# Down weights centred, squared sums by ScalarE, subtractions moved to GpSimd, and a new order of the work

## The diff under test

The sum over the columns of each row of the down weights is taken out once the weights are rounded (`centre_down`), so the down product has mean zero and the last norm takes no mean off: ScalarE sums its squares, and one VectorE operation scales it and adds the residual. For the norm ahead of the feed-forward part, the mean is that of the input tile, since the attention part that is added has mean zero; ScalarE sums those squares too. The last subtraction of FP4 rounding (`m - x`) goes from VectorE to GpSimd for tiles 0 to 2 and stays on VectorE for tile 3; for the weights it was on GpSimd before as well. The input's moments are taken in steps of two tiles instead of steps of a group. `residual` goes later in GpSimd's order, `ones` and other steps take other places in `PLAN`, and the `busy` matmuls go from 54 in 18 steps to 31 in 7.

```diff
-    moments=(9.55, 21.62, 27.79, 29.84, 33.27),
+    moments=(9.37, 10.6, 11.81, 26.71, 29.65, 31.22, 32.81, 34.04, 36.24, 38.1),
...
-    residual=(22.26, 25.24, 26.0, 26.76, 38.16),
+    residual=(65.3, 68.44, 69.46, 70.49, 79.91),
...
-    if step == 5:
-        return v.tensor_scalar(m, m, 1.0, 1.5 * 2.0 ** 22, ALU.max, ALU.mult)
-    return v.tensor_tensor(x, m, x, ALU.subtract)
-
-
-FP4_STEPS = 7
+    return v.tensor_scalar(m, m, 1.0, 1.5 * 2.0 ** 22, ALU.max, ALU.mult)
+
+
+FP4_STEPS = 6
 
 
 def fp4_out(eng, step, x, m, s, dst, nb):
-    if step == 0:
+    if step < 2:
...
-SHARED = [("kv", 0), ("kv", 1), ("kv", 2), ("turn_past", 0), ("turn_past", 1), ("kv", 3), ("turn_past", 2), ("turn_past", 3), ("wo", 0),
+SHARED = [("kv", 0), ("kv", 1), ("turn_past", 0), ("kv", 2), ("turn_past", 1), ("kv", 3), ("turn_past", 2), ("turn_past", 3), ("wo", 0),
...
-BUSY = [(2, 19), (2, 19), (2, 19), (3, 20), (3, 20), (2, 20), (2, 20), (3, 20), (2, 20), (2, 20), (8, 20), (2, 20), (2, 20), (2, 20),
-        (3, 20), (2, 20), (8, 20), (4, 20)]
+BUSY = [(8, 19), (5, 20), (4, 20), (3, 20), (3, 20), (4, 20), (4, 20)]
...
+        STEPS = [(s, j, min(2, n - j)) for s, (_, n) in enumerate(STATS) for j in range(0, n, 2)]
...
-                    keep_busy(1, 4)
...
-                    pe.wait_ge(w_turned, WCHUNKS)
+                    pe.wait_ge(down_centred, 1)
...
-                    act.wait_ge(fmv_done[s], i + 1)
+                    var = fmv[s][:, i, 1:2]
                     act.wait_ge(cleared, 3)
-                    act.activation(factor[s][:, i:i + 1], fmv[s][:, i, 1:2], ACT.Ln, bias=eps[:, 0:1]).then_inc(fln_done[s], 1)
+                    if s == 0:
+                        act.wait_ge(fmv_done[s], i + 1)
+                        act.activation(factor[s][:, i:i + 1], var, ACT.Ln, bias=eps[:, 0:1]).then_inc(fln_done[s], 1)
+                    else:
+                        if s == 1:
+                            act.wait_ge(f["x3_done"], i + 1)
+                            act.wait_ge(neg_done, 1)
+
+                            act.wait_ge(w_turned, WCHUNKS)
+                            src, less = xb[:, FTILE[i], :], neg_mean[:, FTILE[i]:FTILE[i] + 1]
+                        else:
+                            act.wait_ge(f["f_mm"], i + 1)
+                            src, less = PS[:, DOWN_BANK[i], 0:D], 0.0
+                        act.activation(squared[s - 1], src, ACT.Square, bias=less, accum_out=var).then_inc(fmv_done[s], 1)
+                        act.wait_ge(fmv_done[s], i + 1)
+                        act.activation(factor[s][:, i:i + 1], var, ACT.Ln, scale=1.0 / D, bias=eps[:, 0:1]).then_inc(fln_done[s], 1)
...
-            def moments(s):
+            def moments(m):
+                s, j, count = STEPS[m]
                 lo, n = STATS[s]
-                v.wait_ge(xb_in if s == 0 else xk_in[s - 1], 16)
+                if j == 0:
+                    v.wait_ge(xb_in if s == 0 else xk_in[s - 1], 16)
                 src, off = (xb, KT) if s == 0 else (xk, 0)
-                for i in range(lo, lo + n):
-                    v.bn_stats(stats[:, i, :], src[:, i - off, :]).then_inc(st_done, 1)
-                for i in range(lo, lo + n):
-                    v.wait_ge(st_done, stat_tiles[s] + i - lo + 1)
-                    v.bn_aggr(mv[:, i, :], stats[:, i, :]).then_inc(mv_done, 1)
-                v.wait_ge(mv_done, stat_tiles[s + 1])
-                v.tensor_scalar(e_tok[:, lo:lo + n], mv[:, lo:lo + n, 1], RMS_EPS * (1.0 + RMS_EPS), RMS_EPS * RMS_EPS * LN_EPS,
-                                ALU.mult, ALU.add).then_inc(e_done, 1)
+                for x in range(j, j + count):
+                    v.bn_stats(stats[:, lo + x, :], src[:, lo + x - off, :]).then_inc(st_done, 1)
+                for x in range(j, j + count):
+                    v.wait_ge(st_done, stat_tiles[s] + x + 1)
+                    v.bn_aggr(mv[:, lo + x, :], stats[:, lo + x, :]).then_inc(mv_done, 1)
+                if j + count == n:
+                    v.wait_ge(mv_done, stat_tiles[s + 1])
+                    v.tensor_scalar(e_tok[:, lo:lo + n], mv[:, lo:lo + n, 1], RMS_EPS * (1.0 + RMS_EPS), RMS_EPS * RMS_EPS * LN_EPS,
+                                    ALU.mult, ALU.add).then_inc(e_done, 1)
...
+            def centre_down(_):
+                v.wait_ge(w_turned, WCHUNKS)
+                v.tensor_reduce(down_sums[:], wdn, AXIS_X, ALU.add).then_inc(down_summed, 1)
+                v.wait_ge(down_summed, 1)
+                v.scalar_tensor_tensor(out=wdn, in0=down_sums[:].unsqueeze(2).to_broadcast([P, len(FC), D]), scalar=-1.0 / D, in1=wdn,
+                                       op0=ALU.mult, op1=ALU.add).then_inc(down_centred, 1)
...
-            def moments1(i):
-                v.wait_ge(f["x3_done"], i + 1)
-                fmoments(1, i, xb[:, FTILE[i], :])
...
-                normalise(1, i, z[i % 2], xb[:, FTILE[i], :]).then_inc(f["z_done"], 1)
+                v.wait_ge(frs_done[1], i + 1)
+                v.tensor_scalar(z[i % 2], xb[:, FTILE[i], :], mv[:, KT + FTILE[i], 0:1], factor[1][:, i:i + 1], ALU.subtract, ALU.mult).then_inc(f["z_done"], 1)
...
-            def moments2(i):
-                v.wait_ge(f["f_mm"], i + 1)
-                fmoments(2, i, PS[:, DOWN_BANK[i], 0:D])
-
             def y_step(i):
-                after(v, f["final_done"], i - 1)
                 v.wait_ge(frs_done[2], i + 1)
-                normalise(2, i, y[i % 2], PS[:, DOWN_BANK[i], 0:D]).then_inc(f["y_done"], 1)
-                v.wait_ge(f["y_done"], i + 1)
-                v.tensor_tensor(xb[:, FTILE[i], :], xb[:, FTILE[i], :], y[i % 2], ALU.add).then_inc(f["final_done"], 1)
+                v.scalar_tensor_tensor(out=xb[:, FTILE[i], :], in0=PS[:, DOWN_BANK[i], 0:D], scalar=factor[2][:, i:i + 1], in1=xb[:, FTILE[i], :],
+                                       op0=ALU.mult, op1=ALU.add).then_inc(f["final_done"], 1)
...
-            fp4_out(eng, 0, x, m, s, dst, width // FB).then_inc(sub, 1)
-            eng.wait_ge(sub, i % (FN - 1) + 1)
-            fp4_out(eng, 1, x, m, s, dst, width // FB).then_inc(q_done, 1)
+            for step in range(2):
+                fp4_out(eng, step, x, m, s, dst, width // FB).then_inc(sub, 1)
+                eng.wait_ge(sub, 2 * (i % (FN - 1)) + step + 1)
+            fp4_out(eng, 2, x, m, s, dst, width // FB).then_inc(q_done, 1)
...
+                    pool.tensor_scalar(neg_mean[:], mv[:, cols, 0], -1.0, None, ALU.mult).then_inc(neg_done, 1)
...
-                fp4_step(pool, FP4_STEPS - 1, None, WX[b], WM[b], WS[b], WCHUNK // FB).then_inc(w_sub, 1)
-                pool.wait_ge(w_sub, 2 * m + 1)
-                fp4_out(pool, 0, WX[b], WM[b], WS[b], None, WCHUNK // FB).then_inc(w_sub, 1)
-                pool.wait_ge(w_sub, 2 * m + 2)
-                fp4_out(pool, 1, WX[b], WM[b], WS[b], ffw[:, WCHUNK * m:WCHUNK * (m + 1)], WCHUNK // FB).then_inc(w_done, 1)
+                for step in range(2):
+                    fp4_out(pool, step, WX[b], WM[b], WS[b], None, WCHUNK // FB).then_inc(w_sub, 1)
+                    pool.wait_ge(w_sub, 2 * m + step + 1)
+                fp4_out(pool, 2, WX[b], WM[b], WS[b], ffw[:, WCHUNK * m:WCHUNK * (m + 1)], WCHUNK // FB).then_inc(w_done, 1)
```

More of the change, by code:

```diff
@@ L84 @@
[L84 to L95, removed]
@@ L105 @@
[L105 to L116, removed]
@@ L117 @@
[L117 to L177, removed]
+    centring=(3.11, 5.85),
@@ new lines @@
+    fold=(4.9, 11.36),
+    ones=(6.66, 9.36),
+    fold_copy=(8.66,),
+    moments=(9.37, 10.6, 11.81, 26.71, 29.65, 31.22, 32.81, 34.04, 36.24, 38.1),
+    w1_copy=(11.46, 11.92),
+    token_factor=(12.58, 30.96, 32.8, 35.36, 39.42),
+    take_w1=(12.84,),
+    qkv=(12.88, 15.17, 16.48, 17.77, 19.08),
+    qkv_copy=(15.27, 16.58, 18.22, 19.33, 20.47),
+    square=(15.9, 17.21, 18.85, 19.96, 21.1),
+    values=(15.9, 17.21, 20.29, 20.84, 21.39),
+    rotate=(15.9, 17.58, 19.22, 21.38, 24.59),
@@ new lines @@
+    lengths=(17.07, 20.36, 20.87, 24.08, 26.2),
+    root=(17.69, 22.0, 22.54, 24.69, 28.17),
+    rot=(17.76, 18.83, 21.94, 23.94, 25.87),
+    unit_q=(18.75, 23.15, 23.62, 25.73, 29.18),
+    unit_k=(19.74, 22.85, 23.39, 25.32, 28.8),
+    turn=(20.37, 24.87, 25.62, 32.86, 36.87),
+    q_copy=(21.58, 27.32, 27.75, 35.06, 37.98),
+    k_copies=(22.53, 27.94, 28.56, 35.62, 39.68),
+    scores=(21.45, 29.74, 34.12, 37.65, 42.8, 46.47, 50.77, 53.68, 56.93, 63.03, 66.27, 69.64, 72.44, 74.86, 77.51, 79.93, 83.04,
+        85.47, 88.6, 91.02, 94.13, 97.77, 100.24, 103.44, 106.24, 109.39, 111.88, 115.49, 118.9, 121.91, 124.32, 127.94, 130.37,
+        133.69, 136.69, 139.09, 141.61, 144.54, 146.71, 149.81, 152.3, 154.73, 157.36, 160.81, 163.81, 167.02, 169.42, 172.05,
+        175.2, 179.18, 193.48, 197.53),
@@ new lines @@
+    exps=(25.22, 32.96, 35.87, 38.89, 44.55, 48.79, 52.01, 55.43, 61.16, 64.27, 67.51, 70.88, 73.68, 76.11, 78.75, 81.17, 84.28,
```

(107 more changed lines are left out.)

23 lines of the change are left out of this document (removed).

## The program it belongs to

```python
def fp4_quant_dequant(x):            # blocks of 16 along the last dim
    scale = jnp.maximum(jnp.max(jnp.abs(xb), axis=-1, keepdims=True) / 6.0, 1e-12)
    xn = xb / scale
    idx = jnp.searchsorted(_MID, jnp.abs(xn))
    q = _GRID[idx] * jnp.sign(xn) * scale
    ...
# attention, D = 256, 16 query heads, 4 key heads
x = hidden
x = x + global_latent_attn(rmsnorm(x, norm1_w), g_wq, g_kv_down, g_k_up, g_v_up, g_wo)
x = x + local_gqa_attn(rmsnorm(x, norm2_w), l_wq, l_wk, l_wv, l_wo)
# feed-forward, 256 -> 704 -> 256
gate = fp4_linear(x, w_gate)
y = fp4_linear(x, w_up)
h = silu(gate) * y
return fp4_linear(h, w_down)
# the whole
x = x + layernorm(attn(layernorm(x)))
x = x + layernorm(ffn(layernorm(x)))
```

## Baseline

| | before |
|---|---|
| median of 3 runs | 263.41 us (263.38 to 265.19) |
| profiled execution, its time | 262.19 us |
| its span | 260.6 us |
| TensorE matmul busy | 220.9 us (85%) |
| VectorE busy | 179.8 us (69%) |
| ScalarE busy | 148.5 us (57%) |
| GpSimd busy | 95.4 us (37%) |
| chain of waits, largest shares | PE 48%, DVE 25%, issue 13%, ACT 9%, POOL 2% |

### One profiled run, no edit

The page is one execution under the profiler, slowest core; times in us unless marked ns, Lnnn a source line. Parts: engine busy times, 40 slices in busy tenths (PEclk is TensorE's granted clock), DMA queues, the critical chain, the costliest instruction groups (busy, mean ns, idle before and its releaser), DMA issues.

```text
span 260.6 us, 6344 instructions; the slowest of 8 cores (259.8 to 260.6 us)
## 1 busy us (share of the span) xinstructions
PE 220.9 (85%) x2080; PEld 128.8 (49%) x2080; DVE 179.8 (69%) x431; ACT 148.5 (57%) x264; POOL 95.4 (37%) x116
## 2 busy tenths in 40 slices
PE   5979757999967878999999899989869897957992
PEld 5647424655333333565444345344445476745871
DVE  3469568466999998688966253766667676895852
ACT  2176432675757675787888667977453626215320
POOL 3059989542536662252845011122110033044000
PEclk9999975999999999999999999999995999999997
DMA  6999009100000000000000000000000000000010
GB/s 137 276 331 318 13 3 296 46 4 0 3 0 3 0 4 4 3 3 0 3 3 3 3 1 3 0 3 1 3 0 1 4 0 0 3 0 20 4 40 20
DMA packets 4783, 10.11 MB, mean 39 GB/s; under 512 B 464, under 2 KB 2448, under 8 KB 4624
## 3 DMA queue, kind: packets, MB, share of 16 engines
q1 hardware_dynamic: 4336, 9.19, 11.2%
q10 hardware_dynamic: 416, 0.52, 0.8%
HBM read 9.18 MB, written 0.52 MB: 37 GB/s over the span
## 4 chain that ended last, share of the span: by engine, by line
PE 48%; DVE 25%; issue 13%; ACT 9%; POOL 2%; DMA 1%; DVEq 1%; ACTq 0%; POOLq 0%
PE PS L636 15%; PE PS L704 10%; PE PS L854 7%; ACT probs L954 4%; PE PS L592 3%; PE PS L801 2%; DVE ARENA L227 2%; PE PS L571 2%; DVE ARENA L221 2%; DVE SB L1162 2%; PE PS L781 2%; PE PS L539 1%; POOL x L1423 1%; DVE ARENA L230 1%; PE PS L827 1%
## 5 line engine op out<-in xcount | busy, mean ns | idle before, releaser
L954 ACT ACTIVATE probs<-PS 128x1024 f32<-128x1024 f32 (+1 forms) x104 | 97.4, 989 | 36.4 <-PE PS L636 34.4
L704 PE MATMUL PS<-probs,vals 128*32 128x512 f32 (+3 forms) x496 | 55.4, 533 | 5.8 <-DVE SB L1162 3.8
L241 POOL TENSOR_TENSOR ARENA<-ARENA 128x544 f32<-128x544 f32 (+2 forms) x14 | 18.1, 1296 | 47.4 <-DVE ARENA L233 46.3
L539 PE MATMUL PS<-averages 128*128 128x128 f32 x164 | 25.2, 298 | 1.4 <-POOL eps L1398 1.4
L539 PEld LDWEIGHTS PS<-averages 128*128 128x128 f32 x164 | 22.9, 208 | 5.6 <-issue 4.1
L854 PE MATMUL PS<-ffT,ARENA 128*128 128x352 f32 x64 | 22.8, 491 | 3.2 <-DVE ARENA L1339 2.5
L636 PE MATMUL PS<-q,kpast 32*128 32x256 f32 (+1 forms) x384 | 23.0, 360 | 1.7 <-ACT probs L954 1.5
L704 PEld LDWEIGHTS PS<-probs,vals 128*32 128x32 f32 (+1 forms) x496 | 11.1, 107 | 24.4 <-issue 22.4
L636 PEld LDWEIGHTS PS<-q,kpast 32*128 32x128 f32 x384 | 15.9, 184 | 11.8 <-issue 11.5
L636 PE MATMUL PS<-qsel,kpast 32*128 32x256 f32 (+1 forms) x288 | 17.3, 360 | 2.8 <-ACT probs L954 2.7
L636 PEld LDWEIGHTS PS<-qsel,kpast 32*128 32x128 f32 x288 | 12.0, 184 | 12.3 <-issue 12.1
(11 more groups left out here) (148 smaller groups left out, 376.9 us busy)
## 6 DMA issues: line engine op xcount, KB each, us to landing
ARENA<-in_xkT SPq DMA_DIRECT2D x3, 512.0 KB, 10.8
ARENA<-in_xk SPq DMA_DIRECT2D x3, 512.0 KB, 11.4
ARENA<-in_w_gu SPq DMA_DIRECT2D x1, 1408.0 KB, 6.6
ARENA<-in_w_dn SPq DMA_DIRECT2D x1, 768.0 KB, 8.6
xb<-in_xb SPq DMA_DIRECT2D x1, 640.0 KB, 7.4
out<-xb SPq DMA_DIRECT2D x4, 128.0 KB, 2.0
w<-in_l_wqkv SPq DMA_DIRECT2D x1, 384.0 KB, 11.0
w<-in_g_wq ACTq DMA_DIRECT2D x1, 256.0 KB, 3.9
```

The costliest lines, as they stand in the source:

```text
L241: return eng.tensor_tensor(x, m, x, ALU.subtract)
L539: pe.matmul(PS[:, bank, 0:P], averages[:], averages[:], start=True, stop=True)
L704: return pe.matmul(dst, lhs, rhs, start=start, stop=stop, skip_group_check=True)
L954: act.activation(probs[:, n % PBUFS, 2 * side:2 * side + 2, 0:w], PS[:, b:b + 2, 0:w], ACT.Exp, scale=SCALE).then_inc(exp_done, 1)
```

## Forecast, written ahead of the run

Limits: a GpSimd and VectorE chain from 20 to 40 us, VectorE from 64 to 100 us, the last tile's chain alternating between engines in the tail. 2.5 - 1 + 2.6 = 4.1 us off gives 259.3 us, range 255.8 to 263.6.

## Measured

Run time went down by 1.2%.

The changed kernel takes 260.85 us (median of 8 runs, lowest 259.85) against 263.53 us for the kernel before in the same study. The ratio is 0.9884, with a 95% interval of 0.9858 to 0.9909: 1.2% faster, about 3.1 us.

A forecast was written before the change was run, and what follows sets the result against it.

The forecast's parts named there:

- The start of the global scores: From 20 to 40 us, the chain through GpSimd and VectorE shortens with the residual late and moments in pairs: 2.5 us off.
- 1 us given back from 64 to 100 us: Where VectorE is the limit, the residual landing on GpSimd delays weight chunks a little or slows VectorE: 1 us lost.
- Nothing in the middle: Centring the down weights falls in a later stretch where the chain runs through TensorE: given nothing.
- The tail: Last tile's chain alternating between engines: cheaper last norm, tile 3's rounding freed, subtractions moved, shorter feed-forward norm: 2.6 us off.
- the 0.6 us of the forecast: In the tail, the last norm loses the aggregate (0.19 us) and separate add (0.42 us), squares costing about equal: 0.6 us off.
- a way to the other side: In the tail, 31 fillers instead of 54 lower TensorE's clock and GpSimd holds rounding of tiles 1 and 2: 266 us.

## Looking back

### Why the prediction was right, and where it was not

The forecast was 259.3 us, as likely faster by over 1%, range 255.8 to 263.6; measured were 260.85 us, 1.2% faster. The direction and the range held. The sum took 4.1 us off the time and measured were about 3.1 us, but three of its terms were wrong in size, a fourth that it put at nothing was not nothing, and they made up for one another: that the total came so close is luck.

The main cause of the measured outcome is the residual steps moved behind on GpSimd. With that one step alone, the kernel before fell from 264.01 us to 258.76 us (ratio 0.9776, interval 0.9735 to 0.9816). With the same step undone in the changed kernel, the time was that of before (ratio 1.0005, 0.9976 to 1.0034). Everything else in the change together brought nothing without it and took back about half of what it brings. Where the time goes is read from the starts of the 104 exponentials of the scores, which are the same instructions in every kernel.

- **The start of the global scores: 2.5 us expected, more found.** The forecast said that GpSimd's residual tiles (3.65 us) hold the chain there, and that was right. The size was too small: with the residual late alone, the exponentials from the 5th to the 9th take 6.6 us less. The step that was left out is TensorE's clock. Before, TensorE stood idle for 3.18 us until 37.44 us, and the granted clock was 0.50 from 36 to 46 us, the lower of the two levels (1.2 of 2.4 GHz). With the wait shortened the clock is 1.00 there. Four groups of products right behind the wait took 8.61 us at the lower level and take 5.33 us at the full one, so about half of the 6.6 us is the clock and half the wait. The Trainium skill, in "TensorE: Matmul & The Clock Gate", Part 1, says that the gate follows how busy the array has been; the trace agrees: in the last 3 us before its clock fell at 36 us, TensorE was busy 1.25 us in the kernel before, and 2.69 us in the same stretch with the residual late alone, where it kept the full clock.
- **1 us given back from 64 to 100 us: 2.0 us found** with the residual late alone, and 2.5 us in the whole change. The reason was right: GpSimd has 28.85 us of work there in the changed kernel instead of 20.88, and VectorE, the limit, is slowed by it. With the residual late alone the same 29 VectorE operations from the 25th to the 41st exponential take 22.4 us instead of 20.6.
- **Nothing in the middle: wrong.** The forecast gave the stretch of the second layer nothing, since the chain runs through TensorE. The changed kernel loses 4.0 us from the 53rd to the 65th exponential. GpSimd's scaling of the seventh weight chunk now runs beside VectorE's rotation of the second tile; that rotation and the queries take 4.3 us instead of 1.7, ScalarE waits 2.45 us for the lengths with exponentials queued behind, and the clock falls at 126 us. With that chunk later the loss shrinks from 4.0 to 0.9 us and the ratio to before is 0.9767.
- **The opening: not in the sum.** The moments ahead of the copy of the projection weights wait for a load, and put the first projections behind it. The first exponential came 3.8 us late. About 3 us of that is the change; the rest is that most cores of this profile got the full TensorE clock only at about 10 us, and most cores of the profile before at about 5. A late start of this kind reaches the end: with the residual late alone, the core that had the full clock from 4.6 us has its first exponential at 22.9 us and ends at 252.8 us, another without it at 25.4 and 255.1 us.
- **The tail: 2.6 us expected, nothing found.** The last norm is indeed shorter: from the end of the down product to the end of the last addition it took 2.78 us before and takes 1.82 us. This 0.96 us beats the 0.6 us of the forecast. But from the last exponential to the end the kernel takes 53.1 us against 52.5, so the tail as a whole gained nothing. The forecast had named a way to the other side, that with fewer filler matmuls the clock falls in the tail and that GpSimd holds the rounding of tiles 1 and 2. Its first half came true in part: on the slowest core the granted clock is 0.74 from 213 to 226 us, and its tail takes 53.6 us. Cores 1 and 2 keep the full clock there and take 51.4 us, where the cores of the kernel before with the full clock take 52.4: at an equal clock the tail is 1.0 us shorter. Its second half didn't come true: GpSimd doesn't stand in the chain of waits behind 200 us. Between 210 and 225 us the clock falls on six of the eight cores in the changed kernel, and on six with the new order and the old computation; in the kernel before, and with the new computation in the old order with 54 fillers, it falls on none. So the fall goes with the new order and its fillers together; which of the two causes it wasn't tried.
- **Between the 97th and the last exponential 4.8 us were gained, which the forecast didn't see.** One gate and up block fewer stands ahead of the last two bursts of scores, and the clock of 0.57 at 196 to 204 us is gone. With only the residual moved, where the order of these blocks is the old one, 1.6 us of it appear with the clock. The rest comes with the new order: the stretch takes 27.2 us before, 23.0 us with the new order and the old computation, and 27.6 us with the new computation in the old order.

Treating the order and the computation as separate terms that add was the deeper mistake. The new order with the old computation takes 268.05 us (1.2% slower than before), because the last tiles' statistics and roundings then stand in one row on VectorE from 231 to 248 us. The new computation in the old order takes 266.87 us (1.2% slower); in its tail the subtractions given to GpSimd meet VectorE's last quotients, which then take 1.84 us instead of 0.42, and about 1 us of its loss is a late full clock in the opening. Together they don't cost 2.4% but come out 1.2% faster. Neither of the two mixed kernels was fitted to its own steps, so their losses hold for the placing that they had.

### What to carry to other kernels

A step whose result is needed much later should not stand early in a queue that the critical chain passes through: here five such steps cost 2.2%, and of the 6.6 us that they cost at the start of the global scores half was the visible wait and half the low TensorE clock behind it. Moving work to an idle engine is only free if nothing on the chain runs beside it, so look at what the other engine does in those very microseconds. Follow one family of instructions that all versions share, such as the exponentials here; it shows gains and losses that the total cancels.
